# Picking the coarsest image rows by a one-hot product, and rerouting the first attention stage

### Which function is being tuned?

```python
def _level(x, idx, W, b, p, gp):
    t = x.reshape(Bsz, C, h, p, h, p).transpose(0, 2, 4, 3, 5, 1).reshape(Bsz, h * h, p * p * C)
    t = t[:, idx]
    t = t.reshape(Bsz, h * h // gp, gp * p * p * C)
    return t @ W.T + b
...
h = tok(x)                                       # levels p = 1, 2, 4; interpolated, concatenated, times Wf
h = jnp.concatenate([h, txt], axis=1)
h = h + _L0_attn_ref(_layernorm(h), L0_attn_W_attn, L0_attn_b_attn)     # relu(q k^T), causal, 12 heads
h = h + _L0_ffn_ref(_layernorm(h), phi, scale, w1, b1, w2, b2)          # xn, phi l2-normed; softmax; experts
h = h + _L1_attn_ref(_layernorm(h), L1_attn_W_qkv, L1_attn_b_qkv)
h = h + _L1_ffn_ref(_layernorm(h), ...)
```

### What does the change do?

The coarsest level's 256 rows are loaded whole (`x2_s`), its index list is spread to all partitions, VectorE compares it with each partition's row number (`onehot`), and four TensorE products (`pick`) put the rows in order. The two gathers of that level go. The text tokens' rstd is taken by ScalarE's square root and a reciprocal with one Newton step on VectorE (`root0`, `inverse0`). The root of phi's norms moves from ScalarE and five small VectorE operations to one power on GpSimd (`phi_root`). The filler products (`hold`, 20 in all) go. The list of steps up to the routing is ordered anew.

```diff
-HOLD = (3, 14, 3)
...
-        ("gather", 2, 0, 2), ("gather", 1, 0, 1), ("stats0", 0), ("wa_high",), ("rstd0", 0), ("gather", 1, 1, 8),
...
-        ("rstd0", 1), ("stats0", 2), ("gather", 0, 21, 22), ("norm0", 1), ("rstd0", 2), ("turn0", 1),
-        ("gather", 0, 22, 32), ("turn0_h", 1), ("norm0", 2), ("turn0_l", 1), ("join_out", 1, 2, 0), ("turn0", 2),
-        ("v", 1), ("turn0_h", 2), ("phi_squares",), ("qkv", 1, 2), ("turn0_l", 2), ("qkv", 1, 1), ("phi_sums",),
-        ("keys_out", 1), ("qkv", 2, 1), ("qkv_out", 1, 1), ("qkv", 1, 0), ("v_out", 1), ("phi_root",), ("qkv", 2, 2),
-        ("phi_factor",), ("regroup", 1, 0), ("v", 2), ("keys_out", 2), ("qkv_out", 2, 1), ("phi_spread",),
-        ("v_out", 2), ("qkv_out", 1, 0), ("phi_norm",), ("pair", 1, 0, 0), ("regroup", 1, 1), ("fine", 1),
-        ("mask", 1, 0, 0), ("qkv", 2, 0), ("phi_scale",), ("fine_out", 1), ("qkv_out", 2, 0), ("fuse", 0, 1),
...
+        ("gather", 1, 0, 8), ("onehot",), ("stats0", 0), ("root0", 0), ("wa_high",), ("inverse0", 0), ("norm0", 0),
+        ("pick", 2), ("split_wa",), ("turn0", 0), ("rows", 2), ("bias0",), ("rows_turn", 2), ("turn0_h", 0),
+        ("merge",), ("rows_out", 2), ("turn0_l", 0), ("gather", 0, 0, 23), ("level", 2), ("merge_out",), ("rows", 1),
...
+        ("join_out", 0, 2, 0), ("join", 1, 2, 0), ("join_out", 3, 2, 0), ("gather", 0, 23, 25), ("stats0", 2),
+        ("norm0", 1), ("join_out", 1, 2, 0), ("phi_squares",), ("turn0", 1), ("rstd0", 2), ("gather", 0, 25, 32),
+        ("norm0", 2), ("turn0_h", 1), ("turn0", 2), ("turn0_l", 1), ("phi_sums",), ("qkv", 1, 1), ("turn0_h", 2),
+        ("qkv", 1, 2), ("qkv_out", 1, 1), ("turn0_l", 2), ("qkv", 2, 0), ("regroup", 1, 0), ("keys_out", 1),
+        ("qkv", 2, 2), ("qkv_out", 2, 0), ("v", 1), ("keys_out", 2), ("phi_root",), ("v", 2), ("v_out", 1),
+        ("regroup", 1, 1), ("v_out", 2), ("fine", 1), ("phi_factor",), ("qkv", 2, 1), ("fine_out", 1), ("qkv", 1, 0),
+        ("qkv_out", 2, 1), ("fuse", 0, 1), ("phi_spread",), ("fuse_out", 0, 1), ("stats0", 3), ("qkv_out", 1, 0),
+        ("pair", 0, 0, 2), ("phi_norm",), ("rstd0", 3), ("fuse", 1, 1), ("relu", 0, 0, 2), ("phi_scale",),
...
             sp.dma_start(idx_s[:, :], idx).then_inc(idx_in, 16)
+            sp.dma_start(picks, idx2.partition_broadcast(P)).then_inc(picks_in, 16)
+            sp.dma_start(place_c, place).then_inc(picks_in, 16)
 
             sp.dma_start(h[:, :, NT - 1, :], txt.rearrange("b t d -> t b d")).then_inc(txt_in, 16)
             sp.dma_start(ident[:, :], ident_in).then_inc(square_in, 16)
             sp.dma_start(wa_s, chunked(wa)).then_inc(wa_in, 16)
+            sp.dma_start(x2_s, chunked(x2)).then_inc(x2_in, 16)
...
+            def do_phi_root():
+
+                pool.wait_ge(cleared, 2)
+                pool.wait_ge(phi_ss, 1)
+                pool.tensor_tensor(nw[:, :], ss[:, :], mhalf[:, :], ALU.pow).then_inc(phi_root, 1)
...
-            def do_phi_root():
-                act.wait_ge(phi_ss, 1)
-                act.activation(rt[:, :], ss[:, :], ACT.Sqrt).then_inc(phi_root, 1)
+            def do_root0(g):
+                t, first, end = GROUPS[g]
+                act.wait_ge(stats0_ready[g], 1)
+                act.activation(root[:, first:end, t], veps[:, first:end, t], ACT.Sqrt).then_inc(root0_ready[g], 1)
...
+            def do_onehot():
+
+                dve.wait_ge(picks_in, 32)
+                for c in range(2):
+                    dve.tensor_scalar(onehot[:, c, :], picks, place_c[:, c:c + 1], None, ALU.is_equal
+                                      ).then_inc(onehot_ready, 1)
...
+                y, v = root[:, first:end, t], veps[:, first:end, t]
+                a, b = newton[:, 0, 0:end - first], newton[:, 1, 0:end - first]
+                dve.wait_ge(root0_ready[g], 1)
+                link(dve.reciprocal(y, y))
...
+                link(dve.scalar_tensor_tensor(out=a, in0=y, scalar=-0.5, in1=v, op0=ALU.mult, op1=ALU.mult))
...
+                link(dve.tensor_tensor(b, a, y, ALU.mult))
...
+                dve.scalar_tensor_tensor(out=rstd[:, first:end, t], in0=b, scalar=1.5, in1=y, op0=ALU.add, op1=ALU.mult
+                                         ).then_inc(rstd0_ready[g], 1)
...
+            def do_pick(n):
+
+                pe.wait_ge(x2_in, 16)
+                pe.wait_ge(onehot_ready, 2)
+                p = refill(pe, ("pick", n))
+                for j in range(2):
+                    for c in range(2):
+                        mm = pe.matmul(p[:, D * j:D * j + D], onehot[:, c, P * j:P * j + P], x2_s[:, c, :],
+                                       start=(c == 0), stop=(c == 1))
+                filled(mm, ("pick", n))
...
-            def hold(p, count):
-
-                for n in range(count):
-                    pe.matmul(p[:, 0:P], ones[:, :], ones[:, :], start=True, stop=True)
```

More of the change, by code:

```diff
@@ L83, in steps @@
-        ("join_out", 2, 2, 0), ("blend", 1, 1), ("join_out", 0, 2, 0), ("blend", 0, 1), ("blend_out", 1, 1),
-        ("mix", 1, 2, 0), ("blend_out", 0, 1), ("regroup", 0, 1), ("mix_out", 1, 2, 0), ("fine", 0), ("fine_out", 0),
-        ("join", 1, 2, 0), ("fuse", 0, 0), ("fuse", 1, 0), ("fuse_out", 0, 0), ("stats0", 1), ("fuse_out", 1, 0),
-        ("rstd0", 1), ("stats0", 2), ("gather", 0, 21, 22), ("norm0", 1), ("rstd0", 2), ("turn0", 1),
-        ("gather", 0, 22, 32), ("turn0_h", 1), ("norm0", 2), ("turn0_l", 1), ("join_out", 1, 2, 0), ("turn0", 2),
@@ new lines, in steps @@
+        ("pick", 2), ("split_wa",), ("turn0", 0), ("rows", 2), ("bias0",), ("rows_turn", 2), ("turn0_h", 0),
+        ("merge",), ("rows_out", 2), ("turn0_l", 0), ("gather", 0, 0, 23), ("level", 2), ("merge_out",), ("rows", 1),
+        ("bias_out",), ("rows_turn", 1), ("level_out", 2), ("qkv", 0, 0), ("rows_out", 1), ("level", 1),
+        ("qkv_out", 0, 0), ("qkv", 0, 2), ("level_out", 1), ("v", 0), ("qkv_out", 0, 2), ("fold", 1), ("v_out", 0),
+        ("fold", 2), ("fold_out", 1), ("qkv", 0, 1), ("fold_out", 2), ("blend", 1, 1), ("qkv_out", 0, 1),
@@ new lines, in steps @@
+        ("blend", 0, 1), ("blend_out", 1, 1), ("blend", 0, 0), ("blend_out", 0, 1), ("blend", 1, 0),
+        ("blend_out", 0, 0), ("pair", 2, 2, 2), ("blend_out", 1, 0), ("regroup", 0, 0), ("pair", 0, 2, 2),
+        ("mask", 2, 2, 2), ("mask", 0, 2, 2), ("pair", 3, 2, 2), ("mix", 2, 2, 0), ("mask", 3, 2, 2),
+        ("mix", 0, 2, 0), ("mix_out", 2, 2, 0), ("join", 2, 2, 0), ("mix_out", 0, 2, 0), ("pair", 1, 2, 2),
+        ("regroup", 0, 1), ("join_out", 2, 2, 0), ("fine", 0), ("mask", 1, 2, 2), ("mix", 3, 2, 0), ("fine_out", 0),
@@ new lines, in steps @@
+        ("fuse", 0, 0), ("mix_out", 3, 2, 0), ("join", 3, 2, 0), ("fuse_out", 0, 0), ("fuse", 1, 0), ("stats0", 1),
+        ("mix", 1, 2, 0), ("join", 0, 2, 0), ("fuse_out", 1, 0), ("mix_out", 1, 2, 0), ("rstd0", 1),
+        ("join_out", 0, 2, 0), ("join", 1, 2, 0), ("join_out", 3, 2, 0), ("gather", 0, 23, 25), ("stats0", 2),
+        ("norm0", 1), ("join_out", 1, 2, 0), ("phi_squares",), ("turn0", 1), ("rstd0", 2), ("gather", 0, 25, 32),
+        ("norm0", 2), ("turn0_h", 1), ("turn0", 2), ("turn0_l", 1), ("phi_sums",), ("qkv", 1, 1), ("turn0_h", 2),
@@ new lines, in steps @@
+        ("fuse_out", 1, 1), ("pair", 0, 0, 0), ("norm0", 3), ("turn0", 3), ("mask", 0, 0, 0), ("turn0_h", 3),
+        ("pair", 3, 0, 0), ("turn0_l", 3), ("mix", 0, 0, 0), ("mask", 3, 0, 0), ("v", 3), ("phi_high",),
+        ("qkv", 3, 0), ("v_out", 3), ("qkv", 3, 1), ("mix_out", 0, 0, 0), ("stats0", 4), ("phi_low",),
+        ("pair", 2, 0, 0), ("qkv_out", 3, 0), ("qkv_out", 3, 1), ("mix", 3, 0, 0), ("mask", 2, 0, 0), ("qkv", 3, 2),
+        ("join", 0, 0, 0), ("mix_out", 3, 0, 0), ("pair", 1, 0, 0), ("join_out", 0, 0, 0), ("qkv_out", 3, 2),
@@ new lines, in steps @@
+        ("join", 3, 0, 0), ("mask", 1, 0, 0), ("rstd0", 4), ("mix", 2, 0, 0), ("pair", 0, 1, 2), ("mix_out", 2, 0, 0),
+        ("join_out", 3, 0, 0), ("mix", 1, 0, 0), ("norm0", 4), ("relu", 0, 1, 2), ("pair", 0, 1, 1), ("turn0", 4),
+        ("mix_out", 1, 0, 0), ("mask", 0, 1, 1), ("mix", 0, 2, 1), ("turn0_h", 4), ("pair", 1, 0, 1), ("turn0_l", 4),
+        ("mix_out", 0, 2, 1), ("join", 1, 0, 0), ("relu", 1, 0, 1), ("qkv", 4, 2), ("join_out", 1, 0, 0),
+        ("join", 2, 0, 0), ("keys_out", 4), ("join", 0, 2, 1), ("qkv", 4, 1), ("join_out", 2, 0, 0),
@@ new lines, in steps @@
+        ("pair", 0, 0, 1), ("join_out", 0, 2, 1), ("qkv_out", 4, 1), ("v", 4), ("floor", 0, 0, 1), ("qkv", 4, 0),
+        ("pair", 1, 1, 1), ("qkv_out", 4, 0), ("v_out", 4), ("mix", 0, 1, 0), ("mask", 1, 1, 1), ("pair", 3, 1, 1),
+        ("mix_out", 0, 1, 0), ("pair", 3, 0, 1), ("mask", 3, 1, 1), ("join", 0, 1, 0), ("relu", 3, 0, 1),
+        ("mix", 1, 1, 0), ("join_out", 0, 1, 0), ("stats", 1, 0), ("pair", 1, 0, 2), ("mix_out", 1, 1, 0),
+        ("pair", 1, 1, 2), ("relu", 1, 0, 2), ("rstd", 1, 0), ("mix", 3, 1, 0), ("floor", 1, 1, 2), ("pair", 2, 0, 1),
@@ new lines, in steps @@
```

(98 more changed lines are left out.)

### Where does the old version spend its time?

How to read it: one execution, slowest core, us unless ns; L and a number is a source line. 1 busy time by engine, 2 the same in 40 slices (tenths; PEclk the granted TensorE clock), 3 DMA queues, 4 the chain that set the end, 5 groups by cost and what they waited for, 6 DMA issues and landing times.

```text
span 439.8 us, 9820 instructions
## 1 busy us (share of the span) xinstructions
PE 412.8 (94%) x3683; PEld 349.7 (80%) x3683; DVE 269.4 (61%) x677; ACT 206.7 (47%) x479; POOL 159.8 (36%) x167
## 2 busy tenths in 40 slices
PE   1898979999998999999999999999999999999997
PEld 1676847888663655658999999999999999999996
DVE  4374769688858888773443326232344167799994
ACT  2431556466525353745535444445351014748681
POOL 6777765000447576760000000000000012368883
PEclk9999989999999999999999999999999999999999
DMA  7103812300000000073788787777750000000011
GB/s 195 20 7 78 255 21 67 154 4 3 1 1 1 1 1 0 5 284 121 280 307 297 247 294 245 293 251 297 245 195 0 1 0 1 1 1 1 1 56 54
DMA packets 13705, 47.15 MB, mean 107 GB/s; under 512 B 3984, under 2 KB 8256, under 8 KB 9568
## 3 DMA queue, kind: packets, MB, share of 16 engines
q1 hardware_dynamic: 12288, 45.97, 30.1%
q0 software_dynamic: 1376, 0.59, 1.0%
HBM read 45.38 MB, written 1.18 MB: 106 GB/s over the span
## 4 chain that ended last, share of the span: by engine, by line
PE 66%; DVE 13%; POOL 10%; issue 5%; ACT 3%; DMA 1%; POOLq 0%; DVEq 0%; ACTq 0%
PE ps L1622 16%; PE ps L1341 14%; PE ps L1606 10%; PE ps L1640 7%; PE ps L1612 6%; POOL g L629 6%; PE ps L1516 3%; PE ps L1535 3%; PE ps L1572 2%; DVE sm L1211 2%; ACT ex L838 1%; DVE xn L1104 1%; POOL dw L666 1%; DVE ex L1190 1%; PE ps L1460 1%
## 5 line engine op out<-in xcount | busy, mean ns | idle before, releaser
L1241 DVE TENSOR_TENSOR eok<-ps,eb_s 32x192 f32<-32x192 f32 (+1 forms) x128 | 45.2, 353 | 84.2 <-PE ps L1622 82.7
L868 ACT ACTIVATE hT<-ps,eb_s 128x128 f32<-128x128 f32 x192 | 53.0, 377 | 53.7 <-PE ps L1612 53.6
L1622 PE MATMUL ps<-ew,hT 128*128 128x192 f32 x384 | 70.7, 334 | 0.7 <-ACT hT L868 0.7
L1622 PEld LDWEIGHTS ps<-ew,hT 128*128 128x128 f32 x384 | 61.5, 190 | 4.6 <-ACT hT L868 0.9
L698 POOL MEMSET q_l<- 64x768 f32 x1 | 0.7, 733 | 143.7 <-DVE eok L1241 143.7
L1606 PE MATMUL ps<-slotsT,ew 128*128 128x128 f32 x384 | 48.4, 276 | 0.2 <-issue 0.2
L1606 PEld LDWEIGHTS ps<-slotsT,ew 128*128 128x128 f32 x384 | 46.8, 192 | 0.6 <-issue 0.4
L629 POOL DMA_INDIRECT g<-in_x,idx_s x42 | 41.5, 989 | 14.0 <-issue 12.1
L666 POOL TENSOR_TENSOR dw<-ex,sm 128x512 f32<-128x512 f32 x24 | 24.7, 1050 | 33.5 <-DVE sm L1213 33.5
L1640 PE MATMUL ps<-eok,cwT 128*128 128x192 f32 x192 | 31.9, 326 | 0.0
L1640 PEld LDWEIGHTS ps<-eok,cwT 128*128 128x128 f32 x192 | 31.2, 190 | 0.0
(11 more groups left out here) (223 smaller groups left out, 919.2 us busy)
## 6 DMA issues: line engine op xcount, KB each, us to landing
ew<-in_ew SPq DMA_DIRECT2D x32, 1152.0 KB, 5.1
phi_s<-in_phi SPq DMA_DIRECT2D x1, 1024.0 KB, 9.7
out_tokens<-y_out SPq DMA_DIRECT2D x3, 288.0 KB, 2.2
phi_work<-in_phi_turned SPq DMA_DIRECT2D x1, 768.0 KB, 4.3
eb_s<-in_eb SPq DMA_DIRECT2D x4, 192.0 KB
fw_s<-in_fw SPq DMA_DIRECT2D x1, 768.0 KB, 8.9
g<-in_x,idx_s POOLq DMA_INDIRECT x42, 2.4
wa_s<-in_wa SPq DMA_DIRECT2D x1, 576.0 KB, 5.3
```

Source lines behind the costliest of these rows:

```text
L868: inst = act.activation(hT[:, j % 2, P * m:P * m + P], ps[2 * (j % 2) + m // 3][:, P * (m % 3):P * (m % 3) + P], ACT.Gelu, bias=eb1_s[:, b ...
L1241: inst = dve.tensor_tensor(eok[NS * j:NS * j + NS, bass.ds(it, 1), b, :].rearrange("p k d -> p (k d)"), ps[4 + j % 2][NS * b:NS * b + NS, ...
L1622: mm = pe.matmul(ps[4 + e % 2][:, 0:D], hT[:, e % 2, P * m:P * m + P], ew2_s[e % RING][:, m, :], start=(m == 0), stop=(m == NC - 1))
```

### How long did it take before?

| what | value |
|---|---|
| time, median of 3 | 440.85 us |
| profiled execution, its own time | 441.93 us |
| its span | 439.8 us |
| TensorE busy (PE) | 412.8 us, 94% of the span |
| VectorE / ScalarE / GpSimd busy | 269.4 / 206.7 / 159.8 us |
| PE busy, 0 to 10 us | 0.67 us |
| PE busy, 10 to 50 us | 36.34 us |
| PE busy, 50 to 60 us | 6.73 us, mean granted clock 0.88 |
| PE busy, 60 to 70 us | 9.20 us, mean granted clock 0.95 |
| PE busy, 70 to 135 us | 62.65 us |

### What was expected?

The attention stage was taken as bound by GpSimd's gathers, then TensorE from about 62 us. Transposes 4.6 us earlier less 3.4 us moved behind gave -1.2; +0.8 clock and -0.6 idle made -1.0: 439.8 us, 437.6 to 442.4.

### Did it help?

Change in run time: +0.62%.

The kernel after takes 443.38 us (median of 5 runs, 443.01 to 445.86), the kernel before 440.85 us beside it: a ratio of 1.0062 (95% interval 1.0033 to 1.0091), 2.5 us slower. The forecast was 439.8 us, 437.6 to 442.4. Single runs of one and the same kernel on one chip differ by up to 5.5 us, and chips differ too, so a ratio is always taken against the kernel before on the same chip.

The account below looks back on a forecast made before the run.

Parts of the forecast that it names:

- The gathers' lead: Ahead of the last gathered rows' transposes: about 3.6 us leaves GpSimd's line, and the transposes move up by about 4.6 us.
- The work put behind them: Behind those transposes: phi's norm sums, one pair (0.95 us) and one more projection (about 0.5 us), 3.4 us in all.
- the sums now cover part of the 0.8 us that TensorE idled from 60 to 70 us: -0.6: Behind the last rows' transposes: phi's norm sums, moved there, fill part of TensorE's idle time, for -0.6 us.
- The low clock: After about 6 us of idling ahead of the transposes, up to 1.7 us slow running moves behind; half counted, +0.8 us.
- The text's root and Newton step: Text tokens' rstd: costs about what the wait for GpSimd did, and its delay is hidden by the gathers.
- The way to slower that I had named: Low clock throughout the 6 us gap, next projections, sums and pairs slow, waits among the masks: 442.2 us; slower 0.33.

### Why was the prediction wrong?

The forecast was 439.8 us, 1 us faster; the kernel took 443.38 against 440.85 us, 2.5 us slower.

- **The gathers' lead: right, and larger.** Taking two gathers and one power off GpSimd was to bring the last gathered rows' transposes forward by 4.6 us. They came 5.66 us earlier, at 56.42 in place of 62.08 us.
- **The work put behind them: right.** It was put at 3.4 us: phi's sums, one pair and one projection. At the full clock they took 1.98, 0.95 and about 0.6 us. The account closes where nothing disturbs it: from these transposes to the routing's first products the kernel before took 118.3 - 62.1 = 56.2 us, and with the scaling moved the changed kernel took 116.9 - 57.0 = 59.9, which is 3.7 more.
- **The step that failed: "the sums now cover part of the 0.8 us that TensorE idled from 60 to 70 us: -0.6".** I took the idle time behind the moved work to shrink, and did not ask what the steps drawn forward would run beside. The new order lets GpSimd begin to scale phi by its norms (4.67 us) at 61.74 us, 1.4 us before VectorE normalizes the third token group. Two operations of 0.37 us then took 1.02 and 2.39 us, ending with GpSimd's two, and TensorE, to which the order gave nothing else to do, waited 3.11 us and restarted at half clock. From the last rows' transposes to the routing's first products the kernel took 63.0 us, 6.8 more than the kernel before, of which the work moved behind explains some 3.7; the other 3.1 stand where I had put -0.6. This is the main cause.

  With GpSimd made to wait until the normalizing was done, and nothing else changed, the normalizing took 0.66 us in all, the wait 0.44, and the loss fell from 0.62% to 0.13% of the time before, each measured beside the kernel before on its own chip; on a third chip, in a pair of kernels that differed in this alone, the time fell from 446.64 to 443.79 us.

  The trace of the kernel before had the sign: one VectorE operation on two numbers a partition, begun at 65.87 us, took 0.91 us in place of 0.17, ending with GpSimd's scaling (62.07 to 66.75 us). The Trainium skill, SBUF — State Buffer, section Who interferes with whom, says that VectorE's second pair of ports is GpSimd's only one, that copies and tensor_scalar operations can take it under some conditions, and that whichever of the two engines then comes second "fully blocks". The trace agrees: the normalizing and a regrouping copy were held to the end of GpSimd's operation (2.39 and 2.29 us), while an addition from PSUM, begun beside it, took its usual 0.56 and batch-norm statistics their usual 0.62.
- **The low clock: the right mechanism, the wrong place.** I expected TensorE to idle about 6 us ahead of the last rows, and counted 0.8 us for slow running behind that. In the first profile phi's sums ran at the full clock, since slow projections ahead had filled the wait (0.36 us were left of it). The clock fell behind the wait for the normalizing instead, and with 12 filler products in that wait the stretch behind it was 0.8 us shorter (51.9 against 52.7 us); that this is the size I had counted is luck. On another chip the wait was 2.17 us, the clock fell, the sums took 3.63 us, the routing began 2.4 us later, and the kernel took 446.9 us, 1.23% over the kernel before. With the scaling moved, six filler products in this wait brought the kernel from 442.00 to 440.24 us on one chip; where the kernel before took 441.21, that is 0.26% faster, about the gain that I had forecast for the change without either repair.
- **The text's root and Newton step: right.** I had taken them to cost about what the wait for GpSimd did. From the start of the root to the text's normalizing it took 1.13 us, where GpSimd's power took 1.08. The normalizing began at 9.52 in place of 7.83 us because its rows were loaded later, and the time of 56.42 us above contains that.
- **The way to slower that I had named: not this wait.** It had the clock low in the gap ahead of the last rows and behind it, with waits among the masks, and came to 442.2 us. The low clock came, but the wait was for the normalizing.
- **Not in the forecast: a wait for expert weights.** Behind the routing's first products the kernel after lost another 0.55 us, 322.1 against 321.5 us to the end of the span. With GpSimd's scaling moved alone it was 1.75 us in the profile, so that kernel began the routing 1.35 us ahead of the kernel before and still ended 0.4 us behind it. What sets this wait stays open; every profile without filler products has it and none with them.
- **What did not matter.** The removed fillers, as far as the time goes: put back in their old places they left the kernel at 444.1 us. The later start of the text tokens' projection, which hangs on the last small load: put ahead of that load it left the kernel at 446.64 against 446.90 us, and in the kernel after the first half's transposes came 2.7 us earlier than in the kernel before anyway (37.58 against 40.32 us).

### What carries over to other kernels?

When work is drawn forward on one engine, look at what it will now run beside: here a lead of 5.66 us, of which 3.7 were already spent on work put behind it, was lost because GpSimd's next long operation met two short VectorE operations that all else waited for. An operation whose duration in the trace is several times its usual one, and that ends when GpSimd's does, is a wait that no list of waits shows; order the short operation on the path first and the long one after it. And a place where TensorE waits, as it did here for 0.36 us in one profile and 2.17 in another, is a place to check the granted clock behind it, in more than one profile.

### What did the runs show of the hardware that I had not expected?

GpSimd's two scalings of 2.3 us held VectorE's `TENSOR_SCALAR` and `COPY` operations on data in SBUF (0.37 us became 2.39, 0.17 became 0.91, 0.19 became 2.29), but not every VectorE operation: batch-norm statistics of rows in SBUF took 0.62 us with and without, and an addition that took one operand from PSUM 0.56.

Whether the clock falls in a given place can differ between two profiles of one and the same kernel, here taken on two chips: ahead of phi's sums the kernel after was at 1.00 in one profile (sums 1.98 us, after a wait of 0.36 us) and at half in another (3.63 us, after 2.17 us), and the kernel's time on those chips was 443.4 and 446.9 us. A power of -0.5 on 8 elements a partition took GpSimd 1.67 us, on 2 elements 0.72.
